# Fetching expert rows through an inverted slot table in two mixture-of-experts layers

**Profiler page.** The page is one execution under the profiler, slowest core; times in us unless marked ns, Lnnn a source line. Parts: engine busy times, 40 slices in busy tenths (PEclk is TensorE's granted clock), DMA queues, the critical chain, the costliest instruction groups (busy, mean ns, idle before and its releaser), DMA issues. The chain is left out here.

```text
span 3508.3 us, 46904 instructions
## 1 busy us (share of the span) xinstructions
PE 2917.3 (83%) x13932; PEld 2124.0 (61%) x13933; DVE 1914.5 (55%) x3615; ACT 1425.4 (41%) x2955; POOL 604.9 (17%) x557
## 2 busy tenths in 40 slices
PE   6495659993599798999759999999999999355997
PEld 4494345552588387999636666666666666223664
DVE  4212455523255335444468888888888887262332
ACT  1131435431121023444337766777677777100000
POOL 0202110111301320000111111111111101145554
PEclk8597769996799588999869999999999999677998
DMA  1442001004222201000001000010000100325776
GB/s 37 164 153 82 0 13 27 14 1 180 101 81 79 60 1 49 25 24 0 10 13 34 14 21 19 15 34 13 21 19 15 34 14 2 133 101 151 170 170 134
DMA packets 158714, 195.64 MB, mean 56 GB/s; under 512 B 39057, under 2 KB 129320, under 8 KB 154952
## 3 DMA queue, kind: packets, MB, share of 16 engines
q1 hardware_dynamic: 122072, 131.88, 12.6%
q0 software_dynamic: 22192, 40.13, 4.8%
q10 hardware_dynamic: 14304, 22.02, 1.9%
HBM read 105.38 MB, written 67.80 MB: 49 GB/s over the span
## 5 line engine op out<-in xcount | busy, mean ns | idle before, releaser
L1955 DVE TENSOR_TENSOR l3a_pt_lo<-l3a_pt,l3a_pt_hi 128x512 fp32r<-128x512 f32 (+2 forms) x640 | 461.7, 726 | 90.2 <-ACT l3a_pt L1849 85.8
L1848 ACT ACTIVATE l3a_pt_hi<-l3a_banks 128x512 fp32r<-128x512 f32 (+2 forms) x640 | 382.1, 597 | 314.7 <-PE l3a_banks L1794 254.2
L1849 ACT ACTIVATE l3a_pt<-l3a_banks 128x512 f32<-128x512 f32 (+2 forms) x640 | 378.0, 591 | 0.0
L1929 DVE TENSOR_REDUCE l3a_maxima<-l3a_banks 128x1 f32<-128x1178 f32 x256 | 351.0, 1374 | 2.4 <-PE l3a_banks L1745 1.2
L1794 PE MATMUL l3a_banks<-l3a_pt_hi,l3a_v 128*65 128x512 f32 (+2 forms) x640 | 286.3, 447 | 7.6 <-ACT l3a_out L1863 7.6
L1804 PE MATMUL l3a_banks<-l3a_q,l3a_k 128*128 128x512 f32 (+2 forms) x640 | 257.0, 402 | 6.8 <-ACT l3a_pt L1849 3.0
L1805 PE MATMUL l3a_banks<-l3a_q,l3a_k 72*128 72x512 f32 (+5 forms) x640 | 253.6, 396 | 0.0
L1794 PE MATMUL l3a_banks<-l3a_pt_hi,l3a_v_lo 128*65 128x512 f32 (+2 forms) x640 | 252.6, 395 | 0.0
L1794 PE MATMUL l3a_banks<-l3a_pt_lo,l3a_v 128*65 128x512 f32 (+2 forms) x640 | 252.6, 395 | 0.0
L1745 PE MATMUL l3a_banks<-l3a_k,l3a_q 128*128 128x512 f32 (+1 forms) x768 | 214.4, 389 | 17.9 <-DVE l3a_maxima L1929 16.8
L1745 PEld LDWEIGHTS l3a_banks<-l3a_k,l3a_q 128*128 128x128 f32 x768 | 140.4, 193 | 63.8 <-DVE l3a_maxima L1929 41.7
(11 more groups left out here) (528 smaller groups left out, 6121.6 us busy)
## 6 DMA issues: line engine op xcount, KB each, us to landing
l3f_w<-in_L_ffn_w SPq DMA_DIRECT2D x96, 256.0 KB, 3.1
l0f_w<-in_L_ffn_W ACTq DMA_DIRECT2D x12, 1024.0 KB, 6.6
l3f_slots_x<-l3f_empty SPq DMA_DIRECT2D x10, 1168.0 KB, 14.2
l3f_x_rows<-l3f_slots_x SPq DMA_DIRECT2D x32, 292.0 KB, 4.0
l1f_w<-in_L_ffn_W ACTq DMA_DIRECT2D x18, 512.0 KB, 4.5
l2f_w<-in_L_ffn_w SPq DMA_DIRECT2D x16, 512.0 KB, 4.6
l3a_q<-l3a_q SPq DMA_DIRECT2D x64, 128.0 KB, 2.3
l3a_k<-l3a_k SPq DMA_DIRECT2D x64, 128.0 KB, 2.3
```

The source lines that it names most:

```text
L1848: act.activation(a.pt_hi[0:rows, n % a.pt_slots, :], a.st_bank[0:rows, n % 2, :], ACT.Exp, bias=bias, scale=scale)
L1849: act.activation(a.pt[0:rows, n % 4, :], a.st_bank[0:rows, n % 2, :], ACT.Exp, bias=bias, scale=scale).then_inc(a.exped, 1)
L1929: dve.tensor_reduce(a.maxima[:, n:n + 1], banks.rearrange("p a b -> p (a b)")[:, 0:KEYS], AX.X, ALU.max).then_inc(a.maxed, 1)
L1955: dve.tensor_tensor(a.pt_lo[0:rows, slot, :], a.pt[0:rows, n % 4, :], a.pt_hi[0:rows, slot, :].bitcast(F32), ALU.subtract).then_inc(a.lo_m ...
```

**Timings so far.**

| what | value |
|---|---|
| median of three runs | 3507.36 us (3506.63 to 3508.61) |
| profiled execution, its own time | 3509.95 us |
| span of its trace | 3508.3 us |
| busy share of TensorE, VectorE, ScalarE, GpSimd | 83%, 55%, 41%, 17% |
| layer 0, 132.0 to 156.7 us: TensorE busy | 0.69 us, granted clock 0.50 |
| layer 1, 868.0 to 913.4 us: TensorE busy | 0.67 us, granted clock 0.50 |
| layer 1's expert loop, 914 to 1134 us: TensorE busy | 212.76 us, granted clock 0.99 |
| layer 1's mixing, 1144 to 1215 us: TensorE busy | 61.46 us, granted clock 0.50 |
| expert tiles fetched: layer 0, layer 1 | 21, 38 |

**Task.**

```python
x = x + jnp.tanh(g_ffn[0]) * _L0_ffn_ref(_layernorm(x, axis=-1), ...)
x = x + jnp.tanh(g_ffn[1]) * _L1_ffn_ref(_layernorm(x, axis=-1), ...)

def _L0_ffn_ref(...):                    # E = 8 experts, F = 1024, the best expert alone
    router_probs = jax.nn.softmax(x @ Wr, axis=-1)
    expert_idx = jnp.argmax(router_probs, axis=-1)
    h = jax.nn.gelu(x @ w1 + bb1, approximate=False)      # for each expert
    outs = h @ w2 + bb2
    ...
    out = p_max * next_states

def _L1_ffn_ref(...):                    # E = 8 experts, F = 512, the two best
    gating = jax.nn.softmax(X @ Wg + bg, axis=-1)
    h = jax.nn.silu((X @ W1 + b1) * (X @ W3 + b3))        # for each expert
    expert_outputs = h @ W2 + b2
    ...
    mixed = jnp.sum(topk_w[..., None] * topk_out, axis=2)
    return mixed @ Wf + bf
```

**Patch.** The scatter into `slots_x` is gone. The normalized rows are stored to device memory in token order by one transfer (`rows_x`), and a table `tokens` is made that says for each slot which token it holds. VectorE compares each slot number's tile and place with running numbers, which gives 0/1 matrices; POOL multiplies one of them by the token numbers; and TensorE's matmuls over them put the token numbers into the table (16 in layer 0, 32 in layer 1). For each expert tile VectorE then copies one column of the table to `x_index`, and POOL fetches the tile's 128 rows from `rows_x` by one indirect transfer. SyncE takes over the stores to `slots_y`. Clearing `slots_x` falls away. In layer 1's mixing TensorE transposes tile t + 1 before it multiplies tile t, the output is added one tile later, and the bias, times the gate, is added to `chip.x` by VectorE ahead of the expert loop rather than by matmuls. Layer 0 has the same edits as shown for layer 1, with one choice instead of two, and no mixing.

```diff
+def inverse_constants(pool, sem, places, groups, ids):
+
+    pool.iota(places, [[0, places.shape[1]], [1, P]], base=0, channel_multiplier=0, allow_small_or_imprecise_dtypes=True).then_inc(sem, 1)
+    pool.iota(groups, [[0, groups.shape[1]], [1, groups.shape[2]]], base=0, channel_multiplier=0,
+              allow_small_or_imprecise_dtypes=True).then_inc(sem, 1)
+    pool.iota(ids, [[P, TILES]], base=0, channel_multiplier=1, allow_small_or_imprecise_dtypes=True).then_inc(sem, 1)
+
+
+def split_slots_dve(dve, step, index, group, place, group_int, place_int):
+
+    step(dve.tensor_scalar(group_int, index, 7, None, ALU.logical_shift_right))
+    step(dve.tensor_scalar(place_int, index, P - 1, None, ALU.bitwise_and))
+    step(dve.tensor_copy(group, group_int))
+    step(dve.tensor_copy(place, place_int))
+
+
+def inverse_pe(pe, k, copies, out, in_place, in_group):
+
+    for t in range(TILES):
+        ins = pe.matmul(out, in_place[:, k * TILES * P + t * P:k * TILES * P + (t + 1) * P], in_group[:, k, t, :],
+                        start=k == 0 and t == 0, stop=k == copies - 1 and t == TILES - 1)
+    return ins
...
-    slots_x = nc.dram_tensor("l1f_slots_x", [SLOT_TILES * P, D], F32, kind="Internal").ap()
+    GROUPS_USED = MAX_TILES + 2
+    rows_x = nc.dram_tensor("l1f_rows_x", [TOKENS, D], F32, kind="Internal").ap()
...
+        in_place, places = chip.xt[:].rearrange("p c n -> p (c n)"), sb("places", [P, 1, P])
+        in_group, groups = sb("in_group", [P, K, TILES, GROUPS_USED]), sb("groups", [P, 1, GROUPS_USED])
+        ids = sb("ids", [P, TILES])
+        group_of, place_of = sb("group_of", [P, K, TILES]), sb("place_of", [P, K, TILES])
+        group_int, place_int = sb("group_int", [P, K, TILES], I32), sb("place_int", [P, K, TILES], I32)
+        tokens, x_index = sb("tokens", [P, GROUPS_USED], I32), sb("x_index", [P, 1], I32)
...
@@ l1_ffn, sync @@
+            sp.dma_start(bf[:], I["L1_ffn_bf"].partition_broadcast(P)).then_inc(b2_loaded, 16)
+            sp.wait_ge(turn.staged, TILES)
+            sp.dma_start(rows_x.rearrange("(t p) d -> p t d", p=P), chip.xn[:]).then_inc(stored, 16)
+            sp.wait_ge(cleared, 16 * CLEARS)
             sp.wait_ge(placed, 1)
-            sp.wait_ge(scattered, 16 * K * TILES)
-            sp.dma_start(x_tile[:], slots_x[0:P, :]).then_inc(x_loaded, 16)
             g = one_register(sp, "l1f_sp_g")
             with sp.Fori(0, E) as e:
                 with tiles_of_expert(sp, tile_counts, e, g, MAX_TILES) as at:
-                    sp.wait_ge(x_turned, at)
-                    sp.dma_start(x_tile[:], slots_x[bass.ds(at * P, P), :]).then_inc(x_loaded, 16)
+                    sp.wait_ge(y_kept, at + 1)
+                    sp.dma_start(slots_y[bass.ds(at * P - P, P), :], y_tile[:]).then_inc(y_stored, 16)
+                    sp.wait_ge(y_stored, at * 16)
+                    sp.sem_inc(y_free, 1)
 
         @block.gpsimd
         def _(pool):
             pool.sem_inc(y_free, 1)
             pool.memset(zeros[:], 0.0).then_inc(zeroed, 1)
             routing_constants(pool, constants, order[:], restart[:], thresholds[:], ascending=True)
+            inverse_constants(pool, inverse_made, places[:], groups[:], ids[:])
+            pool.wait_ge(inverse_made, 3)
+            for k in range(K):
+                pool.wait_ge(in_groups, k + 1)
+                pool.tensor_tensor(in_group[:, k, :, :], in_group[:, k, :, :], spread(ids[:], GROUPS_USED), ALU.mult).then_inc(grouped, 1)
+            pool.wait_ge(stored, 16)
+            pool.wait_ge(indexed, 1)
+            pool.indirect_dma_start(x_tile[:], None, rows_x, bass.IndirectOffsetOnAxis(x_index[:], 0)).then_inc(x_loaded, 16)
             pool.wait_ge(placed, 1)
-            pool.wait_ge(turn.staged, TILES)
-            pool.wait_ge(cleared, 16 * CLEARS)
-            for t in range(TILES):
-                for k in range(K):
-                    pool.indirect_dma_start(slots_x, bass.IndirectOffsetOnAxis(index[k][:, t:t + 1], 0), chip.xn[:, t, :], None
-                                            ).then_inc(scattered, 16)
             g = one_register(pool, "l1f_pool_g")
             with pool.Fori(0, E) as e:
                 with tiles_of_expert(pool, tile_counts, e, g, MAX_TILES) as at:
-                    pool.wait_ge(y_kept, at + 1)
-                    pool.dma_start(slots_y[bass.ds(at * P - P, P), :], y_tile[:]).then_inc(y_stored, 16)
-                    pool.wait_ge(y_stored, at * 16)
-                    pool.sem_inc(y_free, 1)
+                    pool.wait_ge(indexed, at + 1)
+                    pool.sem_inc(told, 1)
+                    pool.indirect_dma_start(x_tile[:], None, rows_x, bass.IndirectOffsetOnAxis(x_index[:], 0)).then_inc(x_loaded, 16)
+            done = pool.snap(g, min_val=2, max_val=MAX_TILES + 1)
+            pool.wait_ge(y_stored, done * 16 - 16)
+            pool.sem_inc(told, 1)
             for t in range(TILES):
                 for k in range(K):
-                    pool.indirect_dma_start(fetched[k][:, t, :], None, slots_y, bass.IndirectOffsetOnAxis(index[k][:, t:t + 1], 0)
+                    pool.indirect_dma_start(fetched[k][:, t, :], None, slots_y, bass.IndirectOffsetOnAxis(index[:, k, t:t + 1], 0)
                                             ).then_inc(gathered[t // 2], 16)
 
         @block.tensor
@@ -834,6 +907,11 @@
             pe.wait_ge(chose, 1)
             rank_pe(pe, chip, chosen[:], p_route[:, 128:256].rearrange("p (e t) -> p e t", e=E),
                     p_route[:, 256:384].rearrange("p (e t) -> p e t", e=E)).then_inc(ranked, 1)
+            for k in range(K):
+                pe.wait_ge(grouped, k + 1)
+                pe.wait_ge(at_place, k + 1)
+                ins = inverse_pe(pe, k, K, p_route[:, 384:384 + GROUPS_USED], in_place, in_group[:])
+            ins.then_inc(inverted, 1)
             pe.wait_ge(placed, 1)
             pe.sem_inc(h_done, 4)
             pe.sem_inc(y_done, 1)
@@ -868,21 +946,28 @@
                             ins = pe.matmul(p_y[:, 0:D], hidden[:, f, :], w2[:, u, f, :], start=f == 0, stop=f == FC - 1)
                         ins.then_inc(y_done, 1)
 
-            pe.wait_ge(b2_loaded, 48)
-            for t in range(TILES):
-                s = t % 4
+            def turn_mixed(t):
+                pe.wait_ge(mix_steps, 2 * t + 2)
                 if t >= 2:
                     pe.wait_ge(mixed_kept, t - 1)
-                pe.wait_ge(mix_steps, 2 * t + 2)
                 for c in range(DC):
-                    ins = pe.transpose(p_h[:, t % 2, c * P:(c + 1) * P], mixed[:, s, c * P:(c + 1) * P], chip.ident[:])
+                    ins = pe.transpose(p_h[:, t % 2, c * P:(c + 1) * P], mixed[:, t % 4, c * P:(c + 1) * P], chip.ident[:])
                 ins.then_inc(mixed_turned, 1)
+
+            def multiply_mixed(t):
                 pe.wait_ge(mixed_kept, t + 1)
                 if t >= 2:
                     pe.wait_ge(added, t - 1)
                 for c in range(DC):
-                    pe.matmul(p_h[:, 2 + t % 2, 0:D], mixed_t[:, s, c * P:(c + 1) * P], wf[:, c, :], start=c == 0, stop=False)
-                pe.matmul(p_h[:, 2 + t % 2, 0:D], chip.ones[0:1, :], bf[:], start=False, stop=True).then_inc(out_done, 1)
+                    ins = pe.matmul(p_h[:, 2 + t % 2, 0:D], mixed_t[:, t % 4, c * P:(c + 1) * P], wf[:, c, :], start=c == 0, stop=c == DC - 1)
+                ins.then_inc(out_done, 1)
+
+            pe.wait_ge(b2_loaded, 48)
+            turn_mixed(0)
+            for t in range(TILES):
+                if t + 1 < TILES:
+                    turn_mixed(t + 1)
+                multiply_mixed(t)
 
...
@@ l1_ffn, vector @@
-                slots_dve(dve, step, rank[:], picked[k][:], product[:], place[:], index[k][:])
+                slots_dve(dve, step, rank[:], picked[k][:], product[:], place[:], index[:, k, :])
             dve.sem_inc(placed, 1)
+            split_slots_dve(dve, step, index[:], group_of[:], place_of[:], group_int[:], place_int[:])
+            dve.wait_ge(inverse_made, 3)
+            for k in range(K):
+                dve.tensor_tensor(in_group[:, k, :, :], groups[:].to_broadcast([P, TILES, GROUPS_USED]),
+                                  spread(group_of[:, k, :], GROUPS_USED), ALU.is_equal).then_inc(in_groups, 1)
+            for k in range(K):
+                dve.tensor_tensor(in_place[:, k * TILES * P:(k + 1) * TILES * P].rearrange("p (t r) -> p t r", r=P),
+                                  places[:].to_broadcast([P, TILES, P]), spread(place_of[:, k, :], P), ALU.is_equal).then_inc(at_place, 1)
+            dve.wait_ge(inverted, 1)
+            step(dve.tensor_copy(tokens[:], p_route[:, 384:384 + GROUPS_USED]))
+            dve.tensor_copy(x_index[:], tokens[:, 0:1]).then_inc(indexed, 1)
             dve.wait_ge(b2_loaded, 48)
             dve.sem_inc(y_kept, 1)
             dve.sem_inc(h3_kept, 4)
             dve.sem_inc(h13_kept, 4)
 
```

(61 more changed lines are left out.)

25 lines of the change are left out of this document (16 added, 9 removed).

**Effect.** Change in run time: -1.7%.

The changed kernel took 3444.54 us (median of eight, 3438.93 to 3454.99) against 3505.29 us before (median of eight). The medians are 60.8 us apart. The ratio of the fast executions is 0.9834, with a 95% interval of 0.9819 to 0.9849: 1.7% faster, or 58 us.

The account below looks back on a forecast made before the run. The prediction took the program as a chain of stages, where a gap with all engines waiting for one counts in full. Gains of 12 + 27 + 26 = 65 us off 3507 made 3442 us, range 3428 to 3460 us.

Parts of the forecast that it names:

- the three stretches that gave the gain: Layer 0's scatter, layer 1's scatter and layer 1's mixing: claimed gains of 12, 27 and 26 us.
- the gains of the two scatters: Replacing the scatter gaps of 24.5 us in layer 0 and 44.6 us in layer 1 gains 12 and 27 us.
- Without the wait for the copy and without the bias matmuls about 2.7 us a tile is left, close to the gathers' 2.5 us: Layer 1's mixing: TensorE's 4.30 us a tile falls to 2.7 us; the stage ends at 1187 to 1190 us, gaining 26 us.
- its two halves: Layer 1's mixing: dropping the wait for the copy and dropping the bias matmuls, together leaving about 2.7 us a tile.
- 16 or 32 cold matmuls at about 0.25 us each: Making the slot table in layers 0 and 1: TensorE's matmuls, part of about 13 and 18 us replacing the scatter gaps.
- gains of 12 and 27 us: Time saved where layer 0's and layer 1's scatters give way to the table and fetch.
- the estimates of 13 and 18 us: Time of the new work, from index operations to transposes, replacing the scatter gaps in layer 0 and layer 1.
- the first comparison of layer 1: Slot table on VectorE: comparing 2048 elements takes about 2.2 us a choice, scaled from narrower copies.
- The 4.3 us of bias addition on VectorE partly hides under the fetch.: Layer 1, before the expert loop: the addition is partly covered by the fetch, within about 18 us of new work.
- POOL's fetch stays hidden: Expert loops: copy, issue and landing make 3.5 us within 4.8 us; no change, perhaps 1 us at the ends.
- A rows store that queues behind the weight loads in layer 0: Layer 0: the store of the rows might wait behind weight loads; allowed for in the range, with no separate size.

**Why the prediction came out near, and where its steps were off.**

The prediction gave 3442 us (3428 to 3460) and the kernel took 3444.54 us. It named the three stretches that gave the gain, but their terms were off by 4, 11 and 4 us. That the sum came so near is in part luck: the gains of the two scatters were put 15 us too high together, the mixing's was put 4 us too low, and another 4 us came in places to which the sum gave nothing.

**The main cause.** The largest part of the gain, 30.4 of 58.5 us between the traces, is layer 1's mixing (69.9 to 39.5 us); the stretches in which rows were scattered, and are now fetched through the table, gave 16.0 us in layer 1 and 7.9 us in layer 0. In the mixing, what cost the kernel before its time was the one-row bias matmul, by its own 1.2 us a tile and by the clock: while it stood in each tile, TensorE's granted clock stayed at 0.50 for the whole stage. With that matmul made over 128 rows, in the old order and with as many instructions, the clock rose to 1.00, the mixing took 41.1 us and the kernel 3483.16 us against 3506.7 us.

**"Without the wait for the copy and without the bias matmuls about 2.7 us a tile is left, close to the gathers' 2.5 us",** in place of 4.30 us, for a gain of 26 us in the mixing. The path was right: once TensorE needs less than the gathers a tile, the gathers set the end of the stage, and in the changed kernel they did, from the first tiles on and at the low clock too. The sizes were off. In the changed kernel two tiles at a granted clock of 0.50 began 2.19 us apart (1123.09 and 1125.28 us), not 2.7 us. The stage ended 7.2 us after the start of the last gather (1149.40 to 1156.62 us), where the prediction had put 10 to 13 us; that makes up the 4 us by which the gain of 30.4 us passed the forecast.

What the prediction did not see is that its two halves are not equal, and that the clock was part of the matmul's price. With the transposes ahead and the one-row matmul kept, the clock stayed at 0.50 and the mixing took 57.9 us. With the bias added early and the old order of the transposes, a tile took 3.0 us at 1.2 GHz, but 1.9 us after the clock had risen to 2.4 GHz, and the mixing took 41.7 us. So the reordering gives 12 us alone, and 2 us once the bias matmul is gone.

**"16 or 32 cold matmuls at about 0.25 us each" in the slot table, and gains of 12 and 27 us.** This term was mis-sized. The 32 matmuls of layer 1 took 13.85 us, the 16 of layer 0 7.03 us: 0.43 and 0.44 us each, in two instructions each, at clock 0.50. Nearly all of that lies on the path: with every second one left out, the two stretches were 6.2 and 3.2 us shorter. The 0.25 us is near the pace of one instruction at the low clock (0.22 us), and a float32 matmul here is two. The trace before warned of it: layer 0's 32 routing matmuls, of 8 columns, stand there as 64 instructions in 10.99 us, 0.34 us a matmul at a granted clock of 0.64. With 0.43 us the estimates of 13 and 18 us become 16 and 24 us, and with the held-up fetch below layer 1's becomes 28 us, where 29.2 us was measured. Most of what is left fits the first comparison of layer 1, which took 3.37 us beside POOL's multiplications where 2.2 us was forecast.

**"The 4.3 us of bias addition on VectorE partly hides under the fetch."** This step failed: it delayed the fetch instead. POOL's first fetch in layer 1 took 5.23 us beside the addition of 4.43 us, and 1.19 us with the addition moved ahead of it, which brought the first tile 4.1 us sooner. The Trainium skill, SBUF — State Buffer, section "Who interferes with whom", says that a VectorE instruction with two inputs in SBUF contends with a GpSimd instruction that reads SBUF. The 5.23 and 1.19 us agree with it, as the addition has two such inputs and the fetch reads its indices from SBUF; that the reading is what waited, no run here singles out.

**The expert loops: "POOL's fetch stays hidden", with no change in time.** Right: 219.3 us against 218.5 us from the first to the last copied tile in layer 1, though the indirect fetch comes after an extra copy.

**"A rows store that queues behind the weight loads in layer 0"**, a risk that widened the range, did not come: POOL's first fetch waited for the table's index (8.39 us, released by VectorE's copy, at 144.70 us), not for the store, which was issued at 112.2 us and landed 14.1 us later.

What the sum left out is small: 1.1 us sooner gathers, with SyncE storing the last result, and 3.9 us in pieces elsewhere, the largest of them 2.0 us between the end of layer 0 and layer 1's slot numbers. Their causes were not looked for.

**What to carry to other kernels.**

Before you cost a stage, read TensorE's granted clock over it, and ask whether the change takes away what holds it down: here the matmul's own 1.2 us was half its price, since a tile in the old order went from 4.30 us to 1.9 us when it was gone. Count a matmul's instructions in its row, and take its duration from matmuls of the same type at the same clock. Look at what runs beside an operation that is moved off the critical engine: VectorE's long addition was free under TensorE's matmuls and cost 4 us beside POOL's fetch.

**What the runs showed of the hardware that was not expected.**

- **A one-row matmul in each tile and the clock.** In the two kernels profiled here with a 1x128 by 1x256 matmul in each mixing tile (the kernel before, and the changed one with that matmul put back), the granted clock was 0.50 throughout the stage, once with TensorE busy 9.0 of 10 us and once 10.0 of 10 us. In the six others, without it or with 128 rows in its place, it rose toward 1.00 within 15 us of the stage's start, though in those without any bias matmul it fell back now and then (to 0.66 in some windows of 5 us, and to 0.50 in one from 1130 to 1135 us of the kernel with the bias added under the table's matmuls). The Trainium skill, TensorE: Matmul & The Clock Gate, section "What's actually happening", lets the clock follow how busy the engine has been. By the busy times of these rows alone that does not hold here, and the measurement decides; what the gate counts, no run here shows.
- **VectorE and POOL slow each other.** A comparison over 2048 elements took 2.29 us in layer 0, and each of the two took 3.37 us in layer 1. POOL's multiplication took 2.77 us for 400 elements in layer 0, and 1.74 and 3.33 us for 656 elements each in layer 1. They overlapped in both layers. The times look as if one waited for the other: layer 1's second multiplication began at 861.34 us, the first comparison ended at 863.52 us, and the multiplication ended 1.15 us later. No run here has one without the other.
- **The start of the program varies.** Layer 0's last slot number stood at 131.7 us in the kernel before, and at 127.0 and 125.8 us in the two that share its layer 0; in the others it stood at 122.6 to 131.4 us. A difference of some us in the whole time is therefore not to be put down to an edit; a difference within a stretch is.
